# A four-layer graph network: maxima joined earlier, output in blocks

### What does this kernel compute?

```python
h = relu(layernorm(x))
k, q, v = (typed_linear(h, W, ntype).reshape(n, 4, 16) for W in (Wk, Wq, Wv))
ke, qe, ve = k[src], q[dst], v[src]
kw = typed_head_linear(ke, rel_att, etype)
m = typed_head_linear(ve, rel_msg, etype)
a = (kw * qe).sum(-1) * rel_pri[:, etype].T / sqrt_d
amax = segment_max(a, dst)
ex = exp(a - amax[dst])
alpha = ex / segment_sum(ex, dst)[dst]
h = segment_sum(m * alpha[:, :, None], dst).reshape(n, 64)
x = x + typed_linear(h, Wa, ntype)                        # four types of node, one matrix each
```

### Which lines change?

The maxima's products are issued within the last attention step, 12 of 16 before `add` of the group before and 4 behind it. ScalarE turns PSUM blocks into SBUF in place of VectorE, here and in front of the attention. Shares, transposes, masks and products of the output go by blocks of 4 windows. The types are compared as int32, without a copy to float. The output is stored in four pieces.

```diff
--- before.py
+++ after.py
@@ -204,10 +204,10 @@
 
         spos[0] = 0
         hT2 = cut(NP)
-        typeT = cut(NP)
+        cut(NP)
         hm = [cut(NP), cut(NP)]
         assert spos[0] <= SCRATCH
-        types_i = early[:, 0:N]
+        types_i = early[:, 0:NP]
         twice = hm[0].rearrange("p (w c) -> p w c", c=P)
         kvT = sb("kvT", [P, NP])
 
@@ -267,8 +267,9 @@
         prod = kvT[:, 0:G * D].rearrange("p (g d) -> p g d", d=D)
         msg = [kvT[:, G * D + i * G * AW:G * D + (i + 1) * G * AW].rearrange("p (g c) -> p g c", c=AW) for i in range(2)]
 
-        spos[0] = 3 * NP
+        spos[0] = 0
         run_max = cut(COLS)
+        spos[0] = 2 * G * D
         run = cut(COLS)
         split = recs[:, :, :].rearrange("p t r -> p (t r)")[:, 0:COLS].bitcast(F32)
         again = kvT[:, 0:NW * AW].rearrange("p (w c) -> p w c", c=AW)
@@ -368,7 +369,7 @@
         RUNS = NP // P * AW
         TURNS = T // (2 * G)
 
-        s_final, s_out = sem("s_final"), sem("s_out")
+        s_out = sem("s_out")
         s_var, s_std = sem("s_var"), sem("s_std")
         s_deg, s_degroot = sem("s_deg"), sem("s_degroot")
         s_block = [sem(f"s_block{i}") for i in range(len(block_in))]
@@ -413,10 +414,12 @@
                 sp.dma_start(spread, locals_t[bass.ds(n * G, G), :].rearrange("g e -> (g e)").partition_broadcast(P)).then_inc(s_spread, 16)
 
         def finish(sp):
-            sp.wait_ge(s_final, 1)
-            sp.dma_start(out[0:(NW - 1) * P, :].rearrange("(w p) d -> p w d", p=P), xs[:, 0:NW - 1, :]).then_inc(s_out, 16)
+            for g in range(NW // 8):
+                sp.wait_ge(s_outx, g + 1)
+                sp.dma_start(out[8 * g * P:8 * (g + 1) * P, :].rearrange("(w p) d -> p w d", p=P), xs[:, 8 * g:8 * g + 8, :]).then_inc(s_out, 16)
+            sp.wait_ge(s_outx, NW // 8 + 1)
             sp.dma_start(out[(NW - 1) * P:N, :], xs[0:LASTN, NW - 1, :]).then_inc(s_out, 16)
-            sp.wait_ge(s_out, 32)
+            sp.wait_ge(s_out, 16 * (NW // 8 + 1))
 
         def load_group(sp, g):
 
@@ -451,7 +454,7 @@
                 sp.dma_start(pri[rows, :], rel_pri[h].partition_broadcast(HS)).then_inc(s_weights3, 16)
 
         def types(sp):
-            sp.dma_start(types_i, node_type_4.partition_broadcast(P)).then_inc(s_types, 16)
+            sp.dma_start(types_i[:, 0:N], node_type_4.partition_broadcast(P)).then_inc(s_types, 16)
 
         def load_blocks(sp):
 
@@ -478,6 +481,7 @@
                     act.wait_ge(L[0].turned, g + 1)
                     nc.scalar.activation(hT[0:D, g * 4 * P:g * 4 * P + n], bank(g % 2)[0:D, 0:n], ACT.Copy).then_inc(L[0].turned_sb, 1)
             if k == 3:
+                turned_act(act, *turned3[0])
                 for c in range(CHUNKS):
                     n = min(BANK, NP - c * BANK)
                     act.wait_ge(s_kvp, c + 1)
@@ -916,8 +920,7 @@
         def types_dve(dve, steps):
 
             dve.wait_ge(s_types, 16)
-            steps.after(nc.vector.tensor_copy(typeT[:, 0:N], types_i))
-            steps.after(nc.vector.memset(typeT[:, N:NP], -1.0))
+            steps.after(nc.vector.memset(types_i[:, N:NP], 0))
 
         def read_falls(engine):
 
@@ -1011,9 +1014,9 @@
                 pe.wait_ge(lay.taken[i], (NW + 1 - i) // 2)
             typed_pe(pe, wq_sb, s_qp, s_qn)
 
-        def typed_pe(pe, weights, in_psum, in_sbuf):
-
-            for w in range(NW):
+        def typed_pe(pe, weights, in_psum, in_sbuf, first=0, end=NW):
+
+            for w in range(first, end):
                 if w % 8 == 0 and w >= 16:
                     pe.wait_ge(in_sbuf, w // 8 - 1)
                 for j in range(2):
@@ -1021,18 +1024,20 @@
                 if w % 8 == 7 or w == NW - 1:
                     last.then_inc(in_psum, 1)
 
-        def masked_dve(dve, steps, n):
-
-            lay_turned, lay_sb = turned3[n - 1]
+        def turned_act(act, turned, turned_sb):
+
             for g in range(CHUNKS):
                 cols = slice(g * BANK, min(g * BANK + BANK, NP))
-                dve.wait_ge(lay_turned, g + 1)
-                nc.vector.tensor_copy(hT2[:, cols], bank(g % 2)[:, 0:cols.stop - cols.start]).then_inc(lay_sb, 1)
-                dve.wait_ge(lay_sb, g + 1)
-                for j in range(2):
-                    last = nc.vector.scalar_tensor_tensor(hm[j][:, cols], typeT[:, cols], half[:, j:j + 1], hT2[:, cols], ALU.is_equal, ALU.mult)
-                last.then_inc(s_hm, 1)
-            dve.wait_ge(s_hm, n * CHUNKS)
+                act.wait_ge(turned, g + 1)
+                nc.scalar.activation(hT2[:, cols], bank(g % 2)[:, 0:cols.stop - cols.start], ACT.Copy).then_inc(turned_sb, 1)
+
+        def masked_dve(dve, n, g):
+
+            cols = slice(g * BANK, min(g * BANK + BANK, NP))
+            dve.wait_ge(turned3[n - 1][1], g + 1)
+            for j in range(2):
+                last = nc.vector.scalar_tensor_tensor(hm[j][:, cols], types_i[:, cols], half[:, j:j + 1], hT2[:, cols], ALU.is_equal, ALU.mult)
+            last.then_inc(s_hm, 1)
 
         s_twice2 = sem("s_twice2")
         s_turned2, s_turned2_sb = sem("s_turned2"), sem("s_turned2_sb")
@@ -1046,7 +1051,9 @@
             after = steps.after
             lay = L[3]
             norm_dve(dve, steps, 3)
-            masked_dve(dve, steps, 1)
+            for g in range(CHUNKS):
+                masked_dve(dve, 1, g)
+            dve.wait_ge(s_hm, CHUNKS)
             take_table(dve, lay, 0, R3 * 2 * D)
             for h in range(2):
                 stage3(Group(0, h))
@@ -1121,7 +1128,9 @@
                 steps.wait()
                 dve.sem_inc(dve_held, 1)
                 nc.vector.tensor_tensor(gap[0:D, :], bank(3)[0:D, 0:P], top[0:D, :], ALU.subtract).then_inc(s_gap, 1)
-                nc.vector.tensor_copy(edge_max[:, bass.ds(g.n, 1), :].rearrange("q o c -> q (o c)"), top[0:D, 0:P:P - 1])
+                last = nc.vector.tensor_copy(edge_max[:, bass.ds(g.n, 1), :].rearrange("q o c -> q (o c)"), top[0:D, 0:P:P - 1])
+                if left == 0:
+                    last.then_inc(s_heads, 1)
                 separate(g, first)
                 dve.wait_ge(s_ex, g.n + 1)
                 dve.sem_inc(dve_held, 1)
@@ -1143,7 +1152,6 @@
                 steps.after(nc.vector.tensor_copy(o, i))
             pipeline(dve, step, steps, 4)
             steps.wait()
-            dve.sem_inc(s_heads, 1)
 
         def attend_pe(pe):
             for b in range(ACC_BANKS):
@@ -1179,8 +1187,20 @@
                 pe.wait_ge(s_exp, g.n + 1)
                 pe.sem_inc(pe_held, 1)
                 nc.tensor.transpose(bank(3)[:, 0:D], ex[0:D, :], ident[0:D, 0:D]).then_inc(s_exT, 1)
+                if left == 0:
+                    spread_max(0, 3 * 4)
                 if not first:
                     add(g.prev())
+                if left == 0:
+                    pe.wait_ge(s_heads, 2)
+                    spread_max(3 * 4, G)
+
+            def spread_max(first, end):
+
+                pe.wait_ge(s_heads, 1)
+                for j in range(first, end):
+                    last = nc.tensor.matmul(bank(j // 4 % 3)[0:AW, j % 4 * (2 * T // G):(j % 4 + 1) * (2 * T // G)], heads[0:D, j, :], edge_max[:, :, :].rearrange("q n c -> q (n c)"), start=True, stop=True)
+                last.then_inc(s_runp, 1)
 
             def add(g, last=False):
 
@@ -1229,7 +1249,11 @@
                 nc.scalar.activation(split[0:AW, bass.ds(g.n * (2 * G), 2 * G)], bank(3)[0:AW, 0:2 * G], ACT.Copy).then_inc(s_split, 1)
 
             pipeline(act, step)
-            keep_split(Group(TURNS - 1, 1))
+
+        def attend_last(act):
+
+            act.wait_ge(s_sum, T // G)
+            nc.scalar.activation(split[0:AW, COLS - 2 * G:COLS], bank(3)[0:AW, 0:2 * G], ACT.Copy).then_inc(s_split, 1)
 
         def attend_pool(pool):
             lay = L[3]
@@ -1250,11 +1274,7 @@
 
         def join_pe(pe):
 
-            pe.wait_ge(s_heads, 1)
             pe.wait_ge(s_split, T // G)
-            for j in range(G):
-                last = nc.tensor.matmul(bank(j // 4)[0:AW, j % 4 * (2 * T // G):(j % 4 + 1) * (2 * T // G)], heads[0:D, j, :], edge_max[:, :, :].rearrange("q n c -> q (n c)"), start=True, stop=True)
-            last.then_inc(s_runp, 1)
             pe.wait_ge(s_ended, 1)
             for c in range(CHUNK):
                 last = nc.tensor.transpose(bank(c // 7)[:, c % 7 * AW:(c % 7 + 1) * AW], run[0:AW, c * P:(c + 1) * P], ident[0:AW, 0:AW])
@@ -1263,22 +1283,27 @@
 
         def join_act(act):
 
+            attend_last(act)
             act.wait_ge(s_run, 1)
             nc.scalar.activation(run_max[0:AW, :], run_max[0:AW, :], ACT.Exp).then_inc(s_factor, 1)
 
         def join_dve(dve, steps):
 
             after = steps.after
-            dve.wait_ge(s_runp, 1)
             order = run_max[0:AW, :].rearrange("q (n j c) -> q n j c", j=G, c=2)
             for b in range(4):
```

(60 more changed lines are left out.)

### What did one profiled run look like?

How to read it: one execution, slowest core, us unless ns; L and a number is a source line. 1 busy time by engine, 2 the same in 40 slices (tenths; PEclk the granted TensorE clock), 3 DMA queues, 4 the chain that set the end, 5 groups by cost and what they waited for, 6 DMA issues and landing times.

```text
span 3933.9 us, 91440 instructions
## 1 busy us (share of the span) xinstructions
PE 3131.6 (80%) x31308; PEld 2820.4 (72%) x31309; DVE 2377.9 (60%) x4418; ACT 518.5 (13%) x1848; POOL 2539.5 (65%) x2530
## 2 busy tenths in 40 slices
PE   4888888888887778888888776878888888888883
PEld 2788888878884778777878775345777777777772
DVE  7777777777774677767777774234444444444434
ACT  2111122112112111111211111001000000000000
POOL 1777777777771777777777772004777777777741
PEclk8898988988898888988888887887555555555555
DMA  4222232111124111111111116524222222222220
GB/s 122 46 46 45 46 54 49 43 42 51 43 42 146 42 41 41 41 40 44 45 40 41 41 41 182 202 98 171 75 77 71 76 77 71 75 77 71 75 37 22
DMA packets 246952, 264.16 MB, mean 67 GB/s; under 512 B 175552, under 2 KB 176448, under 8 KB 246640
## 3 DMA queue, kind: packets, MB, share of 16 engines
q0 software_dynamic: 80688, 112.24, 13.8%
q1 hardware_dynamic: 154182, 109.13, 9.0%
q10 hardware_dynamic: 12026, 42.13, 2.8%
HBM read 185.50 MB, written 77.77 MB: 67 GB/s over the span
## 4 chain that ended last, share of the span: by engine, by line
POOL 49%; issue 22%; PE 10%; SPq 10%; DVE 5%; DMA 2%; ACT 1%; POOLq 0%; DVEq 0%; ACTq 0%
POOL kvT L560 29%; POOL scratch L1242 20%; SPq L427 8%; PE acc L664 3%; SPq L423 1%; PE work L1008 1%; PE work L600 1%; PE work L1020 1%; PE acc L637 1%; PE work L628 1%; DMA kvT<-table,stage_row 1%; DMA scratch<-counts 1%; DVE scratch L858 0%; DVE scratch L1517 0%; DVE scratch L1033 0%
## 5 line engine op out<-in xcount | busy, mean ns | idle before, releaser
L560 POOL DMA_INDIRECT kvT<-table,stage_row x1664 | 1681.7, 1011 | 617.3 <-issue 527.9
L628 PE MATMUL work<-scratch 128*128 128x128 bf16 x20800 | 1349.5, 231 | 253.0 <-ACT work L514 159.4
L628 PEld LDWEIGHTS work<-scratch 128*128 128x128 bf16 x20800 | 1310.1, 104 | 290.9 <-issue 289.8
L1242 POOL DMA_INDIRECT scratch<-table,stage_row x832 | 831.3, 999 | 576.1 <-DMA table<-evac 308.2
L858 DVE TENSOR_SCALAR scratch<-iotas,stage_f 128x1664 bf16<-128x1664 f16 x1664 | 1038.7, 684 | 228.8 <-PE work L628 211.5
L637 PE MATMUL acc<-kvT,scratch 128*128 128x65 f32 x3328 | 503.3, 322 | 154.9 <-DVE kvT L865 132.8
L637 PEld LDWEIGHTS acc<-kvT,scratch 128*128 128x128 f32 x3328 | 487.6, 237 | 172.5 <-issue 172.5
L1195 PE MATMUL acc<-kvT,scratch 128*128 128x68 f32 x1664 | 368.7, 423 | 70.7 <-issue 70.7
L1195 PEld LDWEIGHTS acc<-kvT,scratch 128*128 128x128 f32 x1664 | 358.9, 332 | 80.0 <-issue 80.0
L1164 PE MATMUL work<-q_parts,scratch 128*128 x2496 | 323.6, 232 | 75.8 <-issue 72.2
L1164 PEld LDWEIGHTS work<-q_parts,scratch 128*128 128x128 bf16 x2496 | 259.7, 104 | 148.8 <-issue 92.0
(11 more groups left out here) (246 smaller groups left out, 1434.3 us busy)
## 6 DMA issues: line engine op xcount, KB each, us to landing
kvT<-table,stage_row POOLq DMA_INDIRECT x1664
scratch<-locals_t SPq DMA_DIRECT2D x52, 512.0 KB
counts<-digits ACTq DMA_DIRECT2D x25, 832.0 KB
scratch<-counts SPq DMA_DIRECT2D x25, 832.0 KB, 7.8
counts<-digits ACTq DMA_DIRECT2D x25, 768.0 KB
scratch<-counts SPq DMA_DIRECT2D x25, 768.0 KB, 7.1
recs<-records SPq DMA_DIRECT2D x832, 2.0 KB
table<-evac SPq DMA_DIRECT2D x26, 512.0 KB, 2.6
```

Of the source, the lines that this page charges most:

```text
L560: pool.indirect_dma_start(ring[:, h, j, 0:D], None, table, bass.IndirectOffsetOnAxis(stage_row[h][:, j:j + 1], 0)).then_inc(lay.gathered[h ...
L628: last = nc.tensor.matmul(bank(s // 4)[:, s % 4 * P:(s % 4 + 1) * P], wide[(h * G + j) % WIDE][:, s * P:(s + 1) * P], hotb[h][:, j, :], st ...
L1242: pool.indirect_dma_start(rows3[h][:, j, :], None, table3, bass.IndirectOffsetOnAxis(stage_row[h][:, j:j + 1], 0)).then_inc(lay.gathered[h ...
```

### What were the times without the change?

| | us |
|---|---|
| median of 3 runs | 3935.39 |
| the profiled execution's own time | 3935.72 |
| its span | 3933.9 |
| PE busy | 3131.6 (80%) |
| DVE busy | 2377.9 (60%) |
| POOL busy | 2539.5 (65%) |
| ACT busy | 518.5 (13%) |
| L1030, VectorE's copy of a turned block, mean of 7 in the ending | 0.627 |
| end of VectorE's last addition to the end of the span | 3927.41 to 3933.9 |

### What was predicted before the run?

The ending was taken as a chain with one engine working at a time; savings of 12.5 + 9.6 + 3 + 2.5 = 27.6 us from 3935.4 gave 3908 us, in 8 of 10 cases 3902 to 3916.

### Faster or slower?

The kernel now needs 0.88% less time.

The changed kernel takes 3899.14 us in the median of 4 runs (3898.16 to 3901.53), the kernel before 3934.16 us beside it (3931.87 to 3936.98): ratio 0.9912, 95% interval 0.9894 to 0.9929. The profiled execution took 3898.16 us, with a span of 3896.3 us.

What follows compares the result with a forecast made beforehand.

Steps and rivals of the forecast that it cites:

- The join: Crossing maxima's products moved ahead of the last two additions, copies and scans beneath the last: exponential ends 3836.5, not 3849.0, 12.5 us saved.
- The output: From shares to last product, done by blocks with TensorE as the limit: 30.3 us in place of 39.9, 9.6 saved.
- The node stage: Before the attention, ScalarE copies let transposes go at 1.13 us a block, not 2.05; k/v products start about 3 us sooner.
- A lower clock in the node stage: Before the attention: named among the likeliest, smaller misses of the forecast; no size given.
- The store: After the last addition: with three pieces gone ahead, an estimated 4 us follow in place of 6.5, saving 2.5.
- The feared way to slower: Attention loop, code laid out anew, loses 0.7 us in each of 52 gather groups: 36 us given back, 3944 us.

### Why was the prediction right in direction and short in size?

The kernel became 35.0 us faster (3934.16 to 3899.14, ratio 0.9912, interval 0.9894 to 0.9929). The terms of the forecast add up to 27.6 us, and its 3908, with a range down to 3902, was worked out from a kernel before of 3935.4. The main cause was the one forecast: an ending in which one engine worked at a time was overlapped. Two stretches carry most of it: the join, where partial sums of targets that cross tiles are brought to one maximum, gave 13.2 us, and the output stage 11.1. With the products that spread those maxima alone put back behind the last sums, the stretch from the last transpose of the attention's exponentials to the end of the join's exponential took 41.9 us in place of 28.9; with the output's stages whole again, the output took 36.5 in place of 28.8. By the rows of the trace 8 us more were won than forecast, half of them in the node stage in front of the attention; that took the result out of the range.

Term by term:

- **The join, 12.5 forecast, 13.2 measured.** Right in mechanism. The products lengthened TensorE's path by 4.4 us, as forecast (5.8 less the 1.4 us in which it used to stand idle ahead of its additions), and copies and scans vanished beneath the last addition.
- **The output, 9.6 forecast, 11.1 measured.** TensorE is the limit, as forecast, and the first products start 4.1 us behind the first share (3.9 forecast). With the stages whole again, the interleaving proved to be 7.7 of the 11.1; the other 3.4 lie where ScalarE's block copies are, which no run has alone. The size was off because the 17 remaining transposes were priced at 0.28 us, a quarter of the 1.13 us that a first group of four takes. That group holds the latency of a transpose alone (0.48 us); 25 in a row took 5.84 us, 0.23 each, and between products four lengthened TensorE's path by some 0.65, 0.16 each.
- **The node stage, 3 forecast, 7.0 measured: the step that failed.** The sentence was that transposes, with ScalarE copying their blocks, "can go at 1.13" us a block in place of 2.05, so that the first products for keys and values start "about 3 us sooner". Two things were wrong. The transposes were priced too high here as well: the products started 4.7 us sooner after the first transpose (5.4 in place of 10.1). And the products themselves became shorter, which the sum put at nothing: before, the granted clock was 0.50 until some 5 us into them, after, 1.00 from less than 1 us on, and from their start to the first product for the table it took 11.9 us in place of 14.2. With the block copies alone given back to VectorE, first transpose to first table product took 24.5 us in place of 17.2, and the clock rose 16 us behind the first transpose in place of 6. With the transposes in that kernel done three times over, so that TensorE's pauses were filled, it took 21.9, the clock being at 1.00 after 3 us. In all five kernels with ScalarE's copies it rose within 3.0 to 6.2 us. So the clock's rise follows from what TensorE does there, not from the place in the program. "A lower clock in the node stage" was named as a way to miss; it went the other way.
- **The store, 2.5 forecast, 3.0 measured.** 3.5 us follow the last addition in place of 6.5; the forecast's 4 was an estimate that no row stood behind, so that it came close is in part luck. With one large piece put back it was 6.4. Of the three pieces issued ahead the third starts only 0.4 us before the last, so what was won is that 8 windows are still to be written behind the last addition, and not 24.
- **Not in the sum: 1.4 us for the cast.** The copy of the types to float, which the change removes, was priced at nothing. It ran beside GpSimd's first scatter of the joined sums, off the chain, and that scatter took 2.36 us in place of 0.99. With the cast alone put back, 2.36 again.

The last five stretches and the node stage, as rows give them, add up to 35.7 us, and the medians differ by 35.0. The profiled spans differ by 37.6: 2.7 us more lie ahead of the last layer norm, 0.9 less in the attention loop. The part ahead of the norm varies by 9 us and the loop by 4 between kernels that are alike there. But 0.8 of the 2.7 us is not of that kind: the types were cast there a first time, on the chain (1.79 us at 2601.03), and from TensorE's last sum to VectorE's first addition behind it 2.7 us passed, while in the changed kernel and the six made from it, none of which has that cast, 1.8 passed. That this is the cast's doing is argued; it was not run alone.

The feared way to slower, 0.7 us in each of 52 gather groups, did not happen: from the first table product to the last group's transpose it took 1159.9 us before and 1160.8 after.

On the clock, the Trainium skill's page "TensorE: Matmul & The Clock Gate", section "What's actually happening", says that a gate sets how many pulses the array gets by how busy it has recently been. The stretch with repeated transposes agrees, 1.00 after 3 us. The output of the changed kernel does not agree: TensorE was busy for 24.53 of 25 us there and the granted clock stayed at 0.50. The measurement decides. On the scatter, the Trainium skill's page "SBUF — State Buffer", section "SBUF: two separate sides", says that some VectorE operations, an fp32 copy among them, hold a port that GpSimd needs to write the descriptors of its own transfers. The int32 to float cast behaves as that would have it: the scatter issued 0.29 us into the cast took 1.37 us longer.

### What carries over to other kernels?

Where the end of a kernel is a chain that changes engines at each link, find the link whose inputs are ready earliest and move it up beneath the longest piece; then cut the rest into blocks until one engine sets the pace. Price a repeated small operation from a row where many follow each other, not from the first few, which hold latency. When a change closes TensorE's pauses, look at the granted clock of the stage behind it, and when it takes work off VectorE, look at what GpSimd issued at that moment, even if neither was on the chain. And where medians vary by more than a term is worth, judge the term by its own stretch of the trace.

### What did the runs show of the hardware?

A VectorE cast of 128x3125 int32 to float, 1.78 us long, stretched a GpSimd indirect transfer issued beside it from 0.99 to 2.36 us, in both kernels that had it.

TensorE's granted clock went from 0.50 to 1.00 (1.2 to 2.4 GHz) 3.0 to 6.2 us behind the first of 25 transposes in the five kernels in which ScalarE copies their blocks and they run with waits of about 0.2 us at most. It took 16 us in both kernels in which they were broken by four waits of 0.9 us, and 3 us where those transposes were tripled. In the output it stayed at 0.50 for 25 us of nearly unbroken work. These lines are of the changed kernel (us, then busy us and instructions of TensorE's products, its weight loads, VectorE, ScalarE and GpSimd, then granted clock, DMA share and GB/s): transposes, then products for keys and values, then output:

```profile
2620.00:2625.60 5.60, 5.59 (x25) 4.62 (x26) 3.84 (x6) 3.00 (x6) 0.00 (x0) 0.50 0.00 1
2625.60:2627.00 1.40, 1.40 (x4) 0.76 (x4) 1.40 (x3) 0.75 (x2) 0.00 (x0) 0.79 0.00 0
2627.00:2629.00 2.00, 2.00 (x6) 0.83 (x5) 2.00 (x4) 0.60 (x1) 0.00 (x0) 1.00 0.00 0
...
3868.00:3893.00 25.00, 24.53 (x117) 24.34 (x117) 12.45 (x26) 2.67 (x5) 0.00 (x0) 0.50 0.11 22
```

And these of the kernel before, up to the rise and across it:

```profile
2622.70:2632.80 10.10, 6.33 (x24) 4.43 (x25) 8.77 (x14) 0.00 (x0) 0.00 (x0) 0.50 0.00 1
...
2637.00:2639.00 2.00, 2.00 (x4) 0.76 (x3) 0.09 (x1) 0.33 (x1) 0.00 (x0) 0.68 0.00 0
2639.00:2646.90 7.90, 7.57 (x21) 3.46 (x19) 0.00 (x0) 3.13 (x6) 0.00 (x0) 1.00 0.00 0
```

Why the output's products do not raise it was not tried.
